# A four-stage transformer pipeline: queries and keys through a scratch by row and part, maxima split before they are transposed, new slice orders

## The diff under test

The scratch gets the shape (2, 128, 3, 512): for queries and keys, each partition's three rows of parts in the order in which the product wants them. A store writes a part to one or two rows (4 stores a turn, as before), and one load brings 48 partitions of one half (4 loads a turn, not 12). The maxima are split into parts in a new VectorE slice `B.p`, both parts are transposed together (32 rows, not 16), copied by `B.m`, and written by two transfers, not four. The orders of all kinds of turns but the first and the last are changed.

```diff
@@ ORDERS, "full"
     "SP": """
         C.tc B.m0 A.load A.qs B.m1 A.ks D.y0 A.ql A.kl D.y1""".split(),
     "PE": """
-        A.down B.s0 C.proj A.up B.s1 D.u0 B.s2 D.u1 C.ht B.s3 D.u2 B.m0 C.f0 B.s4 C.f1 C.f2 A.ht C.f3 B.s5 D.u3 B.t0 B.s6 A.q D.qt0 B.s7 B.t1 A.k B.m1 B.t2 B.o0 A.v B.t3 C.g0 B.o1 B.t4 D.y0 D.qt1 C.g1 B.t5 C.g2 B.t6 C.g3 B.t7 D.y1 B.o2 B.o3 C.xt""".split(),
+        A.down B.s0 C.proj B.s1 A.up D.u0 B.s2 D.u1 B.s3 C.ht D.u2 B.m0 C.f0 C.f1 C.f2 B.s4 A.ht C.f3 B.s5 D.u3 B.t0 B.s6 A.q D.qt0 B.s7 B.t1 A.k B.t2 B.m1 B.o0 A.v B.t3 C.g0 D.y0 B.t4 D.qt1 B.o1 C.g1 B.t5 C.g2 B.t6 C.g3 B.t7 D.y1 B.o2 B.o3 C.xt""".split(),
     "ACT": """
-        A.down D.u0 D.u1 C.ht D.u2 C.f0 C.f1 C.f2 A.ht C.f3 D.u3 B.t0 A.q B.t1 A.k B.t2 D.qt0 B.t3 B.t4 D.qt1 B.t5 A.v B.t6 B.t7 C.xt""".split(),
+        A.down D.u0 D.u1 C.ht D.u2 C.f0 C.f1 C.f2 A.ht C.f3 D.u3 B.t0 A.q B.t1 A.k B.t2 D.qt0 A.v B.t3 B.t4 D.qt1 B.t5 B.t6 B.t7 C.xt""".split(),
     "DVE": """
-        B.s0 C.proj A.up B.s1 C.ln A.lna D.u0 C.lnb B.s2 D.u1 B.s3 A.ln B.m0 A.lnb B.s4 D.quant0 D.u2 B.s5 B.s6 D.u3 B.s7 A.q B.m1 A.k D.quant1 D.y0 B.o1 A.cur C.g3 D.y1 B.o3""".split(),
+        B.s0 C.proj B.s1 A.up C.ln A.lna D.u0 B.s2 C.lnb B.s3 D.u1 B.p0 A.ln D.quant0 B.m0 A.lnb B.s4 D.u2 B.s5 D.u3 B.s6 B.s7 B.p1 A.q B.m1 A.k D.quant1 D.y0 B.o1 C.g3 A.cur D.y1 B.o3""".split(),
...
@@ sync engine
+            def store_part(w, rows, part, stored):
+                dst = qk_scratch[w, :, rows, :]
+                src = part[:, :, :].rearrange("p a b -> p (a b)").unsqueeze(1).to_broadcast([P, dst.shape[1], 2 * L])
+                sp.dma_start(dst, src.bitcast(F32)).then_inc(stored, 16)
+
+            def load_heads(dst, w, par, arrived):
+                for half in range(2):
+                    sp.dma_start(dst[64 * half:64 * half + KQ, par, :, :].rearrange("p (j c) n -> p j (c n)", j=4).bitcast(F32),
+                                 qk_scratch[w, 64 * half:64 * half + 64].rearrange("(j d) r n -> (d r) j n", j=4)).then_inc(arrived, 16)
...
-                            for half in range(2):
-                                for r, w in enumerate(srcs):
-                                    sp.dma_start(
-                                        dst[64 * half + DH * r:64 * half + DH * (r + 1), par, :, :].rearrange("d (j c) n -> d j (c n)", j=4).bitcast(F32),
-                                        qk_scratch[w, 64 * half:64 * half + 64, :].rearrange("(j d) n -> d j n", j=4)).then_inc(arrived, 16)
+                    if (stage, what) == ("A", "qs"):
+                        sp.wait_ge(act_a, at(ACT_A, "qhi1", a))
+                        store_part(0, slice(0, 2), q_hi, qh_out)
+                        sp.wait_ge(dve_a, at(DVE_A, "qlo1", a))
+                        store_part(0, slice(2, 3), q_lo, ql_out)
...
@@ sync engine, B.m
-                            for row, part in ((KQ, m_hi), (KQ + 1, m_lo)):
-                                src = part[2 * GP * half:2 * GP * (half + 1), n % 2, :]
-                                sp.dma_start(Qp[64 * half + row:64 * half + row + 1, 1 - par, GP * n:GP * (n + 1), :].bitcast(F32),
-                                             src.bitcast(F32)).then_inc(mx_in[n], 16)
+                            sp.dma_start(Qp[64 * half + KQ:64 * half + KM, 1 - par, GP * n:GP * (n + 1), :].rearrange("p g n -> p (g n)").bitcast(F32),
+                                         mt[4 * GP * half:4 * GP * (half + 1), n % 2, :].bitcast(F32)).then_inc(mx_in[n], 16)
@@ TensorE
-                    pe.transpose(bank[0][0:4 * GP, 0:P], nmax[:, n % 2].rearrange("p a g r -> p (a g r)"), ident).then_inc(pe_m, 1)
+                    pe.transpose(bank[0][0:8 * GP, 0:P], parts[:, n % 2].rearrange("p h a g r -> p (h a g r)").bitcast(F32), ident).then_inc(pe_m, 1)
@@ VectorE
+                def b_p(n):
+                    dve.wait_ge(dve_s, at(DVE_S, f"max{GP * (n + 1) - 1}", b))
+                    past(dve, pe_m, PE_M, f"m{n}", b, 1)
+                    dve.tensor_copy(parts[:, n % 2, :, 0], nmax[:, n % 2]).then_inc(dve_m, 1)
+                    dve.wait_ge(dve_m, at(DVE_M, f"hi{n}", b))
+                    dve.tensor_tensor(parts[:, n % 2, :, 1], nmax[:, n % 2], parts[:, n % 2, :, 0].bitcast(F32), ALU.subtract).then_inc(dve_m, 1)
...
-                    dve.tensor_copy(m_hi[:, n % 2, :], bank[0][0:4 * GP, 0:P]).then_inc(dve_m, 1)
-                    dve.wait_ge(dve_m, at(DVE_M, f"hi{n}", b))
-                    dve.tensor_tensor(m_lo[:, n % 2, :], bank[0][0:4 * GP, 0:P], m_hi[:, n % 2, :].bitcast(F32), ALU.subtract).then_inc(dve_m, 1)
+                    dve.tensor_copy(mt[:, n % 2, :], bank[0][0:8 * GP, 0:P]).then_inc(dve_m, 1)
```

More of the change, by code:

```diff
@@ L54 @@
 DVE_S = [f"max{p}" for p in range(NP)]
-DVE_M = [f"{part}{n}" for n in range(NG) for part in ("hi", "lo")]
+DVE_M = [f"{part}{n}" for n in range(NG) for part in ("hi", "lo", "t")]
 DVE_O = ["tr0", "rec0", "norm0", "back0", "tr1", "rec1", "norm1", "back1"]
@@ L97 @@
     "SP": """
-        B.m0 A.load B.m1 A.qs A.ks A.kl A.ql""".split(),
+        A.load B.m0 A.qs A.ks B.m1 A.ql A.kl""".split(),
     "PE": """
-        A.down A.up B.s0 B.s1 B.s2 B.s3 B.m0 B.s4 A.ht B.s5 B.s6 B.t0 B.s7 A.q B.m1 B.t1 A.k B.t2 B.o0 B.t3 A.v B.t4 B.t5 B.o1 B.t6 B.t7 B.o2 B.o3""".split(),
+        A.down A.up B.s0 B.s1 B.s2 B.s3 A.ht B.m0 B.s4 B.s5 B.t0 B.s6 A.q B.s7 B.t1 A.k B.m1 B.t2 B.o0 B.t3 A.v B.o1 B.t4 B.t5 B.t6 B.o2 B.t7 B.o3""".split(),
     "ACT": """
-        A.down A.ht B.t0 B.t1 A.q B.t2 A.k B.t3 B.t4 B.t5 B.t6 B.t7 A.v""".split(),
+        A.down A.ht B.t0 A.q B.t1 A.k B.t2 B.t3 B.t4 B.t5 B.t6 A.v B.t7""".split(),
     "DVE": """
-        A.up B.s0 A.lna B.s1 B.s2 A.ln B.s3 B.m0 A.lnb B.s4 B.s5 B.s6 B.s7 B.m1 A.q A.cur A.k B.o1 B.o3""".split(),
+        A.up A.lna B.s0 A.ln B.s1 B.s2 A.lnb B.s3 B.p0 B.m0 B.s4 B.s5 B.s6 A.cur B.s7 B.p1 A.q A.k B.m1 B.o1 B.o3""".split(),
     "POOL": """
@@ L109 @@
     "SP": """
-        C.tc A.load B.m0 A.qs A.ks B.m1 A.ql A.kl""".split(),
+        C.tc B.m0 B.m1 A.load A.qs A.ks A.kl A.ql""".split(),
     "PE": """
-        A.down A.up C.proj B.s0 B.s1 B.s2 C.ht B.s3 C.f0 B.m0 C.f1 B.s4 A.ht C.f2 B.s5 C.f3 B.s6 B.t0 A.q B.s7 A.k B.t1 B.t2 B.m1 B.o0 B.t3 C.g0 C.g1 B.o1 B.t4 C.g2 B.t5 C.g3 B.t6 A.v B.t7 B.o2 B.o3 C.xt""".split(),
+        A.down B.s0 C.proj B.s1 B.s2 B.s3 A.up C.ht B.m0 B.s4 B.s5 C.f0 C.f1 B.s6 C.f2 C.f3 B.s7 A.ht B.m1 B.t0 A.q B.t1 A.k B.t2 A.v B.o0 B.t3 C.g0 B.t4 C.g1 B.t5 B.o1 C.g2 B.t6 C.g3 B.t7 B.o2 B.o3 C.xt""".split(),
     "ACT": """
-        A.down C.ht C.f0 C.f1 A.ht C.f2 C.f3 B.t0 A.q B.t1 A.k B.t2 B.t3 B.t4 B.t5 B.t6 B.t7 A.v C.xt""".split(),
+        A.down C.ht C.f0 C.f1 C.f2 A.ht C.f3 B.t0 A.q B.t1 A.k B.t2 B.t3 B.t4 B.t5 B.t6 B.t7 A.v C.xt""".split(),
     "DVE": """
-        A.up C.proj B.s0 A.lna C.ln B.s1 C.lnb B.s2 B.s3 A.ln B.m0 A.lnb A.cur B.s4 B.s5 B.s6 B.s7 A.q A.k B.m1 C.g3 B.o1 B.o3""".split(),
+        B.s0 C.proj B.s1 C.ln B.s2 C.lnb B.s3 B.p0 A.up B.m0 B.s4 A.lna B.s5 A.ln B.s6 A.lnb B.s7 B.p1 B.m1 A.q A.k B.o1 C.g3 A.cur B.o3""".split(),
     "POOL": """
-        A.down A.up C.proj C.ln A.lna C.ht A.ln A.ht C.g3 C.xt""".split(),
+        A.down C.proj C.ln A.up C.ht A.lna A.ln A.ht C.g3 C.xt""".split(),
   },
@@ L123 @@
     "PE": """
-        B.s0 C.proj B.s1 D.u0 B.s2 D.u1 C.ht B.s3 D.u2 B.m0 C.f0 C.f1 B.s4 C.f2 D.u3 B.s5 B.t0 C.f3 B.s6 B.t1 B.s7 B.t2 D.qt0 B.m1 B.o0 C.g0 C.g1 B.t3 D.y0 D.qt1 B.t4 C.g2 B.t5 B.o1 D.y1 B.t6 C.g3 B.t7 B.o2 B.o3 C.xt""".split(),
+        B.s0 C.proj B.s1 D.u0 B.s2 D.u1 C.ht D.u2 B.s3 C.f0 D.u3 C.f1 B.m0 C.f2 B.s4 C.f3 B.s5 B.t0 D.qt0 B.s6 B.t1 B.s7 D.y0 B.t2 B.o0 B.m1 B.t3 C.g0 C.g1 B.t4 B.o1 D.qt1 B.t5 C.g2 B.t6 B.o2 D.y1 B.t7 C.g3 B.o3 C.xt""".split(),
     "ACT": """
-        D.u0 D.u1 C.ht D.u2 C.f0 C.f1 C.f2 D.u3 B.t0 B.t1 C.f3 B.t2 D.qt0 B.t3 B.t4 D.qt1 B.t5 B.t6 B.t7 C.xt""".split(),
+        D.u0 D.u1 C.ht D.u2 D.u3 C.f0 C.f1 C.f2 C.f3 B.t0 D.qt0 B.t1 B.t2 B.t3 B.t4 B.t5 D.qt1 B.t6 B.t7 C.xt""".split(),
     "DVE": """
-        B.s0 C.proj B.s1 C.ln D.u0 C.lnb B.s2 D.u1 B.s3 D.quant0 B.m0 D.u2 B.s4 B.s5 D.u3 B.s6 B.s7 B.m1 D.quant1 D.y0 B.o1 D.y1 C.g3 B.o3""".split(),
+        B.s0 C.proj B.s1 C.ln D.u0 B.s2 C.lnb D.u1 D.quant0 D.u2 B.s3 B.p0 B.m0 B.s4 D.u3 B.s5 B.s6 B.s7 B.p1 B.m1 D.quant1 D.y0 B.o1 D.y1 C.g3 B.o3""".split(),
     "POOL": """
@@ L135 @@
     "PE": """
-        C.proj D.u0 D.u1 C.ht D.u2 C.f0 C.f1 C.f2 C.f3 D.u3 C.g0 C.g1 D.qt0 C.g2 D.y0 D.qt1 C.g3 D.y1 C.xt""".split(),
+        C.proj D.u0 C.ht D.u1 D.u2 C.f0 C.f1 C.f2 C.f3 D.u3 C.g0 C.g1 D.qt0 C.g2 D.y0 D.qt1 C.g3 D.y1 C.xt""".split(),
     "ACT": """
-        D.u0 D.u1 C.ht D.u2 C.f0 C.f1 C.f2 C.f3 D.u3 D.qt0 D.qt1 C.xt""".split(),
+        D.u0 C.ht D.u1 D.u2 C.f0 C.f1 C.f2 C.f3 D.u3 D.qt0 D.qt1 C.xt""".split(),
     "DVE": """
-        C.proj C.ln D.u0 C.lnb D.u1 D.quant0 D.u2 D.u3 D.quant1 D.y0 C.g3 D.y1""".split(),
+        C.proj C.ln C.lnb D.u0 D.u1 D.quant0 D.u2 D.u3 D.quant1 D.y0 C.g3 D.y1""".split(),
     "POOL": """
```

(57 more changed lines are left out.)

## The program it belongs to

```python
x = x + relu(x @ Wd_b.T + bd) @ Wu_b.T + bu                # A, weights made per batch
x = norm(x) * weight + bias (+ tanh(cond)) ...             # A
q, k, v = split(h @ W_qkv.T + b_qkv)                       # A, 16 heads of 16 columns
attn = softmax(q @ k.T / 4)                                # B, 256 x 256 per head
x = res1 + (attn @ v @ W_o.T + b_o) * a1                   # B, C
x = res2 + (gelu_tanh(h @ W_f1.T + b_f1) @ W_f2.T + b_f2) * a2   # C
val, gate = split(h3 @ up_w.T)                             # D
y = act_quant(val * gelu(gate)) @ weight_quant(down_w).T + x     # D
```

## Where the time went without the edit

| | |
|---|---|
| median of three | 1059.45 us |
| profiled execution, its time | 1056.1 us |
| profiled execution, its span | 1053.4 us |
| granted TensorE clock, mean | 0.904 |
| TensorE busy | 888.7 us (84%) |
| VectorE busy | 584.5 us (55%) |
| ScalarE busy | 480.7 us (46%) |
| GpSimd busy | 272.9 us (26%) |
| chain that ended last | PE 54%, DVE 14%, DMA 12%, issue 10%, SPq 6% |

### Its profile

One profiled execution on the slowest core, in us unless ns is written; L12 is line 12 of the kernel. 1 busy time (PEld: TensorE's weight loads), 2 busy tenths in 40 slices (PEclk: granted clock), 3 DMA queues, 4 the chain that ended last, 5 costly groups with the idle time before them and its releaser, 6 DMA issues.

```text
span 1053.4 us, 17593 instructions
## 1 busy us (share of the span) xinstructions
PE 888.7 (84%) x5852; PEld 654.0 (62%) x5852; DVE 584.5 (55%) x1063; ACT 480.7 (46%) x734; POOL 272.9 (26%) x300
## 2 busy tenths in 40 slices
PE   7633566899897989898989989898989899989986
PEld 4113345576675758576767667575767677767674
DVE  1212566475746656473747575564747475746443
ACT  0113133446463736363644636263635555555551
POOL 3003304240405041322314040504133142411210
PEclk9656577989999989898999999899989999999997
DMA  9995451515152432515161515225251615060000
GB/s 356 393 348 139 142 116 41 116 41 105 39 115 37 109 59 81 85 61 106 41 125 41 105 28 119 40 87 80 81 85 47 119 42 126 12 116 2 27 11 10
DMA packets 51900, 100.86 MB, mean 96 GB/s; under 512 B 8224, under 2 KB 17824, under 8 KB 49136
## 3 DMA queue, kind: packets, MB, share of 16 engines
q1 hardware_dynamic: 51840, 100.18, 37.6%
HBM read 74.38 MB, written 25.25 MB: 95 GB/s over the span
## 4 chain that ended last, share of the span: by engine, by line
PE 54%; DVE 14%; DMA 12%; issue 10%; SPq 6%; POOL 2%; ACT 1%; DVEq 1%; POOLq 0%; ACTq 0%
PE bank L501 20%; DMA Kp<-qk_scratch 8%; PE bank L706 5%; SPq L462 5%; PE bank L678 4%; PE pair_s L632 4%; PE pair_t L501 4%; PE pair_s L667 4%; PE pair_t L653 4%; DVE nmax L1110 3%; DMA hyp<-in_hyper 3%; DVE xc L1072 2%; PE bank L581 2%; PE bank L751 2%; DVE hd L1178 2%
## 5 line engine op out<-in xcount | busy, mean ns | idle before, releaser
L1110 DVE TENSOR_REDUCE nmax<-pair_s 128x4 f32<-128x1024 f32 x128 | 156.4, 1222 | 122.3 <-PE pair_s L632 98.9
L848 ACT ACTIVATE Pr<-pair_t 128x1024 f32<-128x1024 f32 x128 | 131.2, 1025 | 117.7 <-PE pair_t L653 117.5
L706 PE MATMUL bank<-wf,G 128*128 128x256 f32 x512 | 126.5, 391 | 0.0
L632 PE MATMUL pair_s<-Kp,Qp 48*128 48x256 f32 x512 | 68.9, 350 | 65.4 <-DMA Kp<-qk_scratch 41.4
L501 PE MATMUL bank<-wup_hi,hD_hi 128*128 128x512 f32 x256 | 110.8, 433 | 6.9 <-POOL hD_lo L1303 3.2
L1331 POOL TENSOR_TENSOR x<-x,xcr 128x512 f32<-128x512 f32 x16 | 20.5, 1280 | 360.5 <-DVE x L1168 360.5
L706 PEld LDWEIGHTS bank<-wf,G 128*128 128x128 f32 x512 | 92.8, 191 | 17.0 <-issue 0.8
L501 PE MATMUL bank<-wup_lo,hD_hi 128*128 128x512 f32 x256 | 103.0, 403 | 0.0
L501 PE MATMUL bank<-wup_hi,hD_lo 128*128 128x512 f32 x256 | 103.0, 402 | 0.0
L632 PEld LDWEIGHTS pair_s<-Kp,Qp 48*128 48x128 f32 x512 | 42.7, 205 | 96.5 <-issue 59.0
L892 ACT ACT_TABLE_LOAD x30 | 38.5, 1283 | 104.3 <-PE bank L501 104.1
(11 more groups left out here) (170 smaller groups left out, 1922.7 us busy)
## 6 DMA issues: line engine op xcount, KB each, us to landing
hyp<-in_hyper SPq DMA_DIRECT2D x16, 1024.0 KB, 10.2
Qp<-qk_scratch SPq DMA_DIRECT2D x96, 128.0 KB, 4.2
Kp<-qk_scratch SPq DMA_DIRECT2D x96, 128.0 KB, 6.7
tC<-rows_scratch SPq DMA_DIRECT2D x16, 384.0 KB, 5.8
cur_scratch<-gen SPq DMA_DIRECT2D x16, 256.0 KB, 10.1
xT_t<-in_xT SPq DMA_DIRECT2D x16, 256.0 KB, 4.0
x_t<-in_x SPq DMA_DIRECT2D x16, 256.0 KB, 4.2
cur<-cur_scratch SPq DMA_DIRECT2D x32, 128.0 KB, 2.7
```

The source lines that it names most:

```text
L632: mm = pe.matmul(pair_s[:, half, r * L:(r + 1) * L], Qp[lo:lo + KQ, 1 - par, p, r * P:(r + 1) * P], Kp[lo:lo + KQ, 1 - par, p, :], start=T ...
L706: mm = pe.matmul(bank[5][:, r * D:(r + 1) * D], G[:, k, r * P:(r + 1) * P], wf2[:, k, :], start=k == 0, stop=k == FT - 1)
L848: act.activation(Pr[:, p % 4, :, :].rearrange("p a n -> p (a n)"), pair_t[:, :, :].rearrange("p a n -> p (a n)"), ACT.Exp, scale=DH ** -0. ...
L1110: dve.tensor_reduce(nmax[:, n % 2, :, p % GP, :], pair_s[:, :, :].rearrange("p a (r n) -> p a r n", r=RT), AX.X, ALU.max, negate=True).the ...
```

## On the chip

The edit saved 5.1% of the run time.

| | before | after |
|---|---|---|
| median | 1060.43 us (1055.93 to 1067.63, 4 runs) | 1007.87 us (1003.45 to 1008.90, 4 runs) |
| ratio | 1 | 0.949, 95% interval 0.9429 to 0.9551 |
| profiled execution, its time | 1056.1 us | 1003.45 us |
| profiled execution, its span | 1053.4 us | 1001.6 us |
| granted TensorE clock, mean | 0.904 | 0.923 |

A forecast was written before the change was run, and what follows sets the result against it. TensorE bounds a steady turn, stopping once for queries and keys. 12 turns times (3 us of wait + 2.4 of slow clock) is 65 us; times 0.75, 49 us, slightly more with the last batches' order: 1008 us, range 978 to 1045.

The forecast's parts named there:

- The main cause: Steady turns: TensorE stops once a turn for queries and keys through the scratch, 41.4 us in 12 pieces, slow clock behind it.
- The wait, 2.5 to 3.4 us a turn: TensorE's wait for the last load of Kp, about 3.4 us a turn: 2.5 to 3.4 us was expected to go.
- The earlier start, 1.4 us: Sync queue: stage D's first down product, ahead of an output and a score slice, starts the loads about 1.4 us sooner.
- Four loads instead of twelve: Sync queue: at 0.43 us each, fewer loads free about 3.4 us of issue, which comes off only in part, queues being full.
- The slow clock, 2 to 2.9 us a turn: Output projection, score matmuls and up projection behind the wait: the lower clock costs 2 to 2.9 us a turn, mostly recoverable.
- A quarter returned elsewhere: Whole kernel: a quarter of the 65 us returns, as layer norm chains are needed sooner and start and end change little.
- The last batches' order: Last batches: their order was to add slightly more to the 49 us gain.
- The split maxima cost nothing: Split maxima: nothing waits for their small operations.
- The way to be slower: Loading: 48-partition loads land later than 16-partition ones, wider stores delay them, 1.5 us more wait a turn, about 1078 us; chance 0.06.

## Looking back

### Why the prediction was right, and where it wasn't

The forecast was 1008 us, in a range of 978 to 1045, and 1007.87 us were measured. The time and the cause hold. One step inside was wrong and two sizes were off; that the sum still came out within 1 us is luck, as the two sizes, 8 and 11 us too large, pull in opposite directions.

**The main cause: right.** The kernel gained 5.1% because TensorE no longer waits in nearly every turn for the loads of queries and keys, and no longer runs at the lower clock behind that wait. The wait fell from 41.4 us in 12 turns to 5.0 us in one. The kernel before with a single change, the twelve old loads issued ahead of the output store instead of behind it, took 1002.92 us (ratio 0.953), as the full change does (0.949), the intervals overlapping: with the wait down to 4.5 us the whole gain is there, though no transfer and no order of TensorE or VectorE was touched.

**The wait, 2.5 to 3.4 us a turn: right.** 36.4 us went, over 12 turns 3.0 each.

**The earlier start, 1.4 us from moving the down product of stage D forward: right.** In the median steady turn the loads start 4.34 us behind the first product of the second feed-forward layer, and not 5.88. Putting the down product back behind the output slice and the score slice brings back the 5.88 and costs half of the gain: 1022.84 us.

**Four loads instead of twelve: the failed step.** The prediction counted 3.4 us of issue time that the sync queue is spared, and took the transfers' own rate as fixed, as the queues "were already full". The queue was spared 3.7 us (5.05 us from the first issue to the last became 1.33). But in the turn that the prediction read, the last issue was over at 655.6 us and the last load landed at 663.55, with the queues full up to then (shares of 1.10, 1.09 and 1.02 from 652 to 664 us), so freed issue time alone could do little. What changed is the rate. In the middle of the loading, over all steady turns, loads of 16 partitions moved 133 to 143 GB/s at a share of 1.09, in four kernels; loads of 48 partitions moved 169 to 171 GB/s at a share of 1.06 to 1.08, in three. From the first issue to the last landing that made 11.1 us of 13.1. Cutting the wide loads evenly back into twelve brought back the narrow rate (143 GB/s) and the 13 us, and the time rose to 1026.99 us. With the 1.5 us of the earlier start the loads land 3.5 us sooner, so the forecast for the wait came true in part for a reason that the prediction did not have. The page "SBUF — State Buffer" of the Trainium skill, section "Door 1: The DMA port swizzle", states such a mechanism: the rate depends on how many of the memory's ports a transfer's partitions reach, 4 ports for 16 partitions and 8 for 32 or more of one half, and it names 109 and 218 GB/s as their limits. The order of the two rates here agrees; the narrow loads ran above the page's limit for a single transfer (133 to 143 against 109 GB/s), with several of them in flight, and the wide ones below theirs. No run here tells ports apart from other effects of a narrow transfer.

**The slow clock, 2 to 2.9 us a turn: too large.** TensorE's busy time fell by 20.4 us for the same number of matmuls, 1.7 us a turn over 12 turns and not the 2.4 of the sum. The clock stood at its lower level for 155 us and not 205. The projection's matmuls went from 562 to 418 ns on average (median 634, and 379 after); the forecast had taken its size from a single turn, one of those with a median matmul of 634 ns. With the old loads issued first the busy time fell by 31.6 us in the quickest of the runs, so more was there to be had: between 300 and 900 us of that run no single idle gap of TensorE was over 1.4 us, while the changed kernel has 13 of 1.6 to 2.2 us, and the clock fell right behind five of them.

**A quarter returned elsewhere: too large as well.** The two gains make 36.4 + 20.4 = 56.8 us and the span fell by 51.8, so 5 us came back and not 16. What grew is TensorE's wait for the normalised rows of stage C, from 13.0 to 20.7 us. The prediction's reason, that VectorE's layer norm chains are needed sooner, is not what the runs show: with the old loads issued early and the old orders this wait stayed at 13.0 us, though the turns were as short. It came with the new orders: they have it at 20.7 us with the old transfers too, and the old orders at 14.6 us with the new transfers.

**The last batches' order, "slightly more": no.** From the first score product of the last batch to the end it was 108.2 us before (1053.4 - 945.24) and 107.3 after (1001.6 - 894.27). All but 1 us of the gain lies in the turns before that.

**The split maxima cost nothing: right.** TensorE waits 3.3 us in all for their pieces, where it waited 0.7 us for the low parts and 1.9 us for the last maximum before, and with the new loads cut evenly into twelve the kernel, which keeps the split, has the ratio 0.9753, beside 0.9745 for the new orders with the old transfers and the old maxima.

**The way to be slower,** wide loads landing later than narrow ones under full queues, had it the wrong way round: of loads with the same bytes, the wide ones landed 1.5 to 2 us sooner.

### What to carry to other kernels

A wait for a load that one unrelated store in the queue puts off can be cured by the order of that queue alone: one line of the sync engine's list (1002.92 us) was worth as much here as a new layout and the new orders of five kinds of turns (1007.87 us). The stall of TensorE was counted twice here, once in the waits and once in the matmuls behind it, which the granted clock of the next window shows. And a DMA share of 1 is not a rate: look at the GB/s beside it, since here loads of the same bytes over more partitions finished sooner at about the same share. A rate is better taken over many turns than from one window, as single windows here gave 139 and 191 GB/s where the averages are 141 and 171.

### What the runs showed of the hardware

Between 300 and 900 us the granted clock fell to its lower level behind nine of the ten idle gaps of TensorE of 2.8 to 4.1 us in the kernel before, and behind five of the thirteen of 1.6 to 2.2 us in the kernel after. After a gap of 1.6 us it fell three times of nine.

Cutting each load of 48 partitions into 15, 18 and 15 took 1052.64 us, but into 16, 16 and 16 only 1026.99 us, with the same bytes, layout and number of transfers. In the uneven kernel the share of the DMA engines fell to 5 and 6 tenths in the second half of a turn's loading, while the even one kept 1.08. The page "DMA: Bandwidth & Descriptors" of the Trainium skill, section "Why a DMA increments its semaphore by 16 and not by 1", states that a transfer is spread over the largest number of engines, up to 16, that divides the outermost size of both its sides; by that rule 15 partitions use 15 engines and 18 only 9. The fall of the share agrees with it; the engines were not looked at one by one.

Loads of 16 partitions, several in flight, moved 141 GB/s at a share of 1.09, loads of 48 partitions 171 GB/s at 1.06 to 1.08, all in pieces of 2 KB: such a piece is charged with some 245 ns in the one case and 205 ns in the other. So the time of a packet in the profile depends on how the same pieces are grouped into transfers, and not on its size alone.
